# Feed-forward signs packed two to a float16 and decoded on chip, with a reordered last stage and ramp

**Profiler page.** How to read it: one execution, slowest core, us unless ns; L and a number is a source line. 1 busy time by engine, 2 the same in 40 slices (tenths; PEclk the granted TensorE clock), 3 DMA queues, 4 the chain that set the end, 5 groups by cost and what they waited for, 6 DMA issues and landing times.

```text
span 4390.3 us, 63962 instructions; the slowest of 8 cores (4383.9 to 4390.3 us)
## 1 busy us (share of the span) xinstructions
PE 4217.3 (96%) x21106; PEld 1965.6 (45%) x21470; DVE 2610.4 (59%) x2608; ACT 2764.1 (63%) x2805; POOL 757.5 (17%) x370
## 2 busy tenths in 40 slices
PE   5999999999999999999999999999998799999998
PEld 3544444444444444444444444444433344444444
DVE  6746666666666666666666766666567233333333
ACT  3557887878778787877878887778888111111110
POOL 0110110001000101000000001001000544444443
PEclk9999999999999999999999999999999999999999
DMA  8823332233333333333333333332233222222221
GB/s 265 277 104 130 109 116 104 101 119 121 127 115 112 112 128 107 123 133 124 116 105 118 118 128 115 119 118 100 82 121 110 77 92 77 96 92 77 96 86 45
DMA packets 176135, 506.49 MB, mean 115 GB/s; under 512 B 80464, under 2 KB 84560, under 8 KB 152144
## 3 DMA queue, kind: packets, MB, share of 16 engines
q1 hardware_dynamic: 165024, 468.78, 31.2%
q10 hardware_dynamic: 10800, 33.58, 1.9%
HBM read 422.63 MB, written 79.69 MB: 114 GB/s over the span
## 4 chain that ended last, share of the span: by engine, by line
PE 91%; ACT 3%; DVE 2%; issue 2%; DMA 1%; POOL 1%; ACTq 1%; DVEq 0%; SPq 0%; another core or an unknown queue 0%; POOLq 0%
PE pj L531 30%; PE psA L610 19%; PE avb L649 18%; PE psA L729 10%; PE pj L759 7%; PE avb L759 3%; ACT pT L1159 3%; DVE aT L1045 1%; PE mc L665 1%; PE mc L743 1%; PE mc L696 1%; PE mc L683 1%; ACTq L1076 0%; PE mc L688 0%; DVE tre L972 0%
## 5 line engine op out<-in xcount | busy, mean ns | idle before, releaser
L1159 ACT ACTIVATE pT<-psA,negc 128x1024 bf16<-128x1024 f32 x2048 | 2253.2, 1116 | 554.7 <-PE psA L610 531.4
L531 PE MATMUL pj<-xc,WT 128*128 128x512 bf16 x6144 | 1654.7, 379 | 2.5
L610 PE MATMUL psA<-qT,kT 128*128 128x512 bf16 x3973 | 1191.7, 379 | 24.3 <-ACT pT L1159 15.4
L649 PE MATMUL avb<-pT,vh 128*128 128x512 bf16 x3926 | 1161.8, 379 | 7.3 <-ACT pT L1159 0.4
L531 PEld LDWEIGHTS pj<-xc,WT 128*128 128x128 bf16 x6144 | 597.2, 98 | 706.6 <-issue 3.8
L972 DVE TENSOR_TENSOR tre<-pT 128x4096 bf16<-128x4096 bf16 x256 | 598.4, 2338 | 184.3 <-ACT pT L1159 183.4
L649 PEld LDWEIGHTS avb<-pT,vh 128*128 128x128 bf16 x4096 | 399.0, 98 | 487.3 <-issue 8.8
L955 DVE RECIPROCAL rec<-mc 128x512 f32<-128x512 f32 x128 | 429.7, 3357 | 275.9 <-PE mc L696 262.0
L610 PEld LDWEIGHTS psA<-qT,kT 128*128 128x128 bf16 x4096 | 373.7, 98 | 454.8 <-issue 95.4
L469 POOL TENSOR_TENSOR sq<-qT 128x512 bf16<-128x512 bf16 x128 | 165.8, 1295 | 1840.2 <-ACT qT L1099 1840.2
L729 PE MATMUL psA<-woT,oc 128*128 128x512 bf16 x1985 | 447.7, 381 | 21.2 <-DVE xf L1035 17.9
(11 more groups left out here) (100 smaller groups left out, 2556.7 us busy)
## 6 DMA issues: line engine op xcount, KB each, us to landing
xc<-s_xn SPq DMA_DIRECT2D x112, 2048.0 KB, 9.5
xr<-x SPq DMA_DIRECT2D x32, 1024.0 KB, 8.0
xf<-x SPq DMA_DIRECT2D x32, 1024.0 KB, 4.8
out<-xf ACTq DMA_DIRECT2D x32, 1024.0 KB, 3.9
s_xn<-xc SPq DMA_DIRECT2D x32, 512.0 KB, 8.2
s_o<-ostg SPq DMA_DIRECT2D x128, 128.0 KB, 3.8
wst<-wot SPq DMA_DIRECT2D x16, 1024.0 KB, 5.7
wst<-fw SPq DMA_DIRECT2D x16, 1024.0 KB, 6.8
```

The costliest lines, as they stand in the source:

```text
L531: ins = pe.matmul(pj[G % 2].ap(), WT[p][h % 2][:, ic * 128:(ic + 1) * 128], xv[:, :, ic, :], start=(ic == 0), stop=(ic == NCH - 1), skip_g ...
L610: ins = pe.matmul(psA[U % 2][:, j * 512:(j + 1) * 512], kT[h % 3][:, kt * 128:(kt + 1) * 128], qT[h % 2][:, qc * 512:(qc + 1) * 512], star ...
L649: ins = pe.matmul(avb.ap(), vh[h % 3][:, kt * 128:(kt + 1) * 128], pT[HF % 3][:, (kt % 16) * 512:(kt % 16 + 1) * 512], start=(kt == 0), st ...
L1159: act.activation(pT[HF % 3][:, (U % 8) * 1024:(U % 8 + 1) * 1024], psA[U % 2].ap(), AF.Exp, bias=negc[h % 2][:, 2:3]).then_inc(S("exd"), 1)
```

**Timings so far.**

| | before |
|---|---|
| time, median of 3 runs | 4394.25 us |
| time of the profiled execution | 4391.89 us |
| its span | 4390.3 us |
| TensorE matmuls busy | 4217.3 us (96%) |
| VectorE busy | 2610.4 us (59%) |
| ScalarE busy | 2764.1 us (63%) |
| GpSimd busy | 757.5 us (17%) |

**Task.**

```python
# x: (8, 4096, 2048), 16 heads of 128, LoRA rank 16 on q, k, v, o
xn = layernorm(x)
q, k, v = lora_linear(xn, Wq, ...), lora_linear(xn, Wk, ...), lora_linear(xn, Wv, ...)
attn = softmax(q @ k.T * SCALE) @ v                    # per head
attn_out = lora_linear(attn, Wo, bo, Bo, Ao)

a = sign(layernorm(xn) * gamma + beta)                 # -1, 0 or 1
signed_w = sign(weight - mean(weight, axis=1))         # (2048 outputs, 2048 inputs)
ffn_out = (a @ signed_w.T + bias) * alpha
return x + attn_out + ffn_out
```

**Change tried.** The feed-forward weight's signs of two outputs are packed into one float16, 2047 times the sign of output n + 1024 plus the sign of output n (`PACK`). The transposed weight has half the columns, so a row tile has 32 feed-forward matmuls instead of 64. The 16 blocks of inputs are summed in three parts (6, 5 and 5 blocks), each in a bank of its own. ScalarE copies the first part, VectorE adds up the other two, rounds the sum over 2047 (`ROUND` is added and taken away) to get the high outputs' sum, subtracts it to get the low one and adds that to the tile; GpSimd scales and adds the high half. Input signs become float16, and ScalarE copies them from PSUM instead of VectorE. On TensorE parts of the feed-forward alternate with quarters of the next tile's projection, and the transposes of tile t+1 stand among them. In the ramp x is loaded first, the biases come as one array, and transposes, low-rank products and casts are in another order.

```diff
+PACK = 2047.0
+ROUND = 12582912.0
...
-    s_sw = nc.dram_tensor("s_sw", [128, NCH, D], FP8, kind="Internal")
+    s_sw = nc.dram_tensor("s_sw", [128, NCH // 2, D], F16, kind="Internal")
...
-            blk.append(("f", nf, 0))
...
+        if h in (4, 5, 7, 8, 10, 11, 13, 14):
+            blk += [("f", nf, 0), ("f", nf + 1, 0)]
+            nf += 2
...
+    THIRDS = (range(0, 6), range(6, 11), range(11, 16))
...
+            def high_out(t, cg):
+                n = 2 * t + cg
+                cols = slice(1024 + 512 * cg, 1536 + 512 * cg)
+                pool.wait_ge(S("hn"), n + 1)
+                if n == 0:
+                    pool.wait_ge(S("mcm"), len(mcn))
+                if n > 0:
+                    pool.wait_ge(S("ph"), n)
+                pool.tensor_tensor(yh.ap(), hn[n % 2].ap(), al_bc[:, cols], ALU.mult).then_inc(S("py"), 1)
+                pool.wait_ge(S("py"), n + 1)
+                pool.wait_ge(S("oe"), 2 * t + 2)
+                pool.tensor_tensor(xf[t % 4][:, cols], xf[t % 4][:, cols], yh.ap(), ALU.add).then_inc(S("ph"), 1)
+            scale_u(0)
+            add_rest(0)
+            scale_u(1)
+            add_rest(1)
+            for t in range(NT):
+                if t + 2 < NT:
+                    scale_u(t + 2)
+                high_out(t, 0)
+                if t + 2 < NT:
+                    add_rest(t + 2)
+                high_out(t, 1)
...
+            turn_x(0, 0)
+            turn_x(0, 1)
+            turn_x(1, 0)
+            turn_x(1, 1)
             w_low(0, 0)
             w_low(0, 1)
-            for s in range(4):
-                turn_x(s, 0)
-                turn_x(s, 1)
-                if s < 2:
-                    w_low(s + 1, 0)
-                    w_low(s + 1, 1)
+            turn_x(2, 0)
+            turn_x(2, 1)
+            w_low(1, 0)
+            w_low(1, 1)
+            turn_x(3, 0)
+            turn_x(3, 1)
+            w_low(2, 0)
+            w_low(2, 1)
             for c in range(NQC):
                 xv = xc[c % 2].ap().rearrange("p (t c n) -> p t c n", c=NCH, n=128)
                 pe.wait_ge(S("tevX"), 8 * c + 8)
                 for i in range(96):
...
-                    pt = mc.ap().bitcast(BF16)
+                    pe.wait_ge(S("mg"), 2 * a + 1 + b)
+                    pt = mc.ap().bitcast(F16)
                     for i in range(8):
-                        ins = pe.transpose(pt[:, i * 128:(i + 1) * 128], sg[:, (8 * b + i) * 128:(8 * b + i + 1) * 128],
-                                           ident.ap())
+                        ins = pe.transpose(pt[:, i * 128:(i + 1) * 128], sgh[:, (8 * b + i) * 128:(8 * b + i + 1) * 128],
+                                           identh.ap())
                 if kind == "vt":
...
-            def project_out(t, hf):
-                F = 2 * t + hf
-                if F == 0:
+            def project_out(t, q):
+                hf, og = divmod(q, 2)
+                if t == 0 and q == 0:
                     pe.wait_ge(S("ld_wo"), 16)
-                if F < 2:
                     pe.wait_ge(S("exd"), NU)
-                if F >= 2:
-                    pe.wait_ge(S("oe"), F - 1)
-                if hf == 0:
+                if t > 0 and og == 0:
+                    pe.wait_ge(S("oe"), 2 * t + hf - 1)
+                if q == 0:
                     pe.wait_ge(S(f"ld_oc{t % 3}"), 16 * (t // 3 + 1))
-                for og in range(2):
-                    col = hf * 1024 + og * 512
-                    for ic in range(NCH):
-                        ins = pe.matmul(psA[hf][:, og * 512:(og + 1) * 512], oc[t % 3][:, ic * 128:(ic + 1) * 128],
-                                        woT[:, ic * D + col:ic * D + col + 512],
-                                        start=(ic == 0), stop=(ic == NCH - 1), skip_group_check=True)
+                col = q * 512
+                for ic in range(NCH):
+                    ins = pe.matmul(psA[hf][:, og * 512:(og + 1) * 512], oc[t % 3][:, ic * 128:(ic + 1) * 128],
+                                    woT[:, ic * D + col:ic * D + col + 512],
+                                    start=(ic == 0), stop=(ic == NCH - 1), skip_group_check=True)
                 ins.then_inc(S("om"), 1)
-            def turn_a(t):
+            def turn_a(t, hf):
                 pe.wait_ge(S("sgn"), t + 1)
-                for hf in range(2):
-                    if t == 0 and hf == 0:
-                        pe.wait_ge(S("mce"), len(mcn))
-                    if 2 * t + hf > 0:
-                        pe.wait_ge(S("tevA"), 2 * t + hf)
-                    pt = mc.ap().bitcast(BF16)
-                    for j in range(8):
-                        ins = pe.transpose(pt[:, j * 128:(j + 1) * 128],
-                                           abf[:, (8 * hf + j) * 128:(8 * hf + j + 1) * 128], ident.ap())
-                    ins.then_inc(S("trA"), 1)
+                if t == 0 and hf == 0:
+                    pe.wait_ge(S("mce"), len(mcn))
+                if 2 * t + hf > 0:
+                    pe.wait_ge(S("tevA"), 2 * t + hf)
+                pt = mc.ap().bitcast(BF16)
+                for j in range(8):
+                    ins = pe.transpose(pt[:, j * 128:(j + 1) * 128],
+                                       abf[:, (8 * hf + j) * 128:(8 * hf + j + 1) * 128], ident.ap())
+                ins.then_inc(S("trA"), 1)
             swv = swT.ap().rearrange("p (b c n) -> p b c n", c=NCH, n=128)
-            def feed(t):
-                pe.wait_ge(S("tevA"), 2 * t + 2)
-                if t == 0:
+            def feed(t, n):
+                cg, k = divmod(n, 3)
+                Fg = 6 * t + n
+                if n == 0:
+                    pe.wait_ge(S("tevA"), 2 * t + 2)
+                if Fg == 0:
                     pe.wait_ge(S("ld_sw"), 16)
                     pe.wait_ge(S("ave"), LAST + 1)
-                for og in range(4):
-                    Fg = 4 * t + og
-                    if Fg >= 3:
-                        pe.wait_ge(S("fe"), Fg - 2)
-                    for ic in range(NCH):
-                        ins = pe.matmul(fbank[Fg % 3].ap(), aT[t % 2][:, ic * 128:(ic + 1) * 128],
-                                        swv[:, 4 * og:4 * og + 4, ic, :],
-                                        start=(ic == 0), stop=(ic == NCH - 1), skip_group_check=True)
-                    ins.then_inc(S("fm"), 1)
+                if Fg >= 3:
+                    pe.wait_ge(S("fd" if k else "fc"), Fg - 2 if k else Fg // 3)
+                ics = THIRDS[k]
+                for ic in ics:
+                    ins = pe.matmul(fbank[k].ap(), aT[t % 2][:, ic * 128:(ic + 1) * 128],
+                                    swv[:, 4 * cg:4 * cg + 4, ic, :],
+                                    start=(ic == ics[0]), stop=(ic == ics[-1]), skip_group_check=True)
+                ins.then_inc(S("fm"), 1)
             project_out(0, 0)
             project_out(0, 1)
+            project_out(0, 2)
+            turn_a(0, 0)
+            project_out(0, 3)
+            turn_a(0, 1)
             for t in range(NT):
-                if t + 1 < NT:
+                more = t + 1 < NT
+                if more:
                     project_out(t + 1, 0)
-                turn_a(t)
-                if t + 1 < NT:
+                feed(t, 0)
+                feed(t, 1)
+                if more:
+                    turn_a(t + 1, 0)
                     project_out(t + 1, 1)
-                feed(t)
+                feed(t, 2)
+                if more:
+                    turn_a(t + 1, 1)
+                    project_out(t + 1, 2)
+                feed(t, 3)
+                feed(t, 4)
+                if more:
+                    project_out(t + 1, 3)
+                feed(t, 5)
...
+            def pack(pair, k):
+                half = slice(k * 1024, (k + 1) * 1024)
+                dve.wait_ge(S("fsg"), 4 * pair + 3 + k)
+                dve.scalar_tensor_tensor(sgh[:, half], wst[:, half], PACK, sgh[:, half], ALU.mult,
+                                         ALU.add).then_inc(S("mg"), 1)
...
-            def evict_a(t, hf):
-                if hf == 0 and t >= 2:
-                    dve.wait_ge(S("fm"), 4 * (t - 1))
-                if t == 0 and hf == 0:
-                    dve.wait_ge(S("tree"), LAST + 1)
-                dve.wait_ge(S("trA"), 2 * t + hf + 1)
-                dve.tensor_copy(aT[t % 2][:, hf * 1024:(hf + 1) * 1024], mc.ap().bitcast(BF16),
-                                saturate=False).then_inc(S("tevA"), 1)
-            def feed_out(t, og):
-                Fg = 4 * t + og
-                cols = slice(og * 512, (og + 1) * 512)
+            def decode(t, n):
+                cg, k = divmod(n, 3)
+                Fg = 6 * t + n
+                c = 2 * t + cg
+                h, l = hi[c % 2], lo[c % 2]
+                ps = fbank[k]
+                if k == 0:
+                    dve.wait_ge(S("fc"), c + 1)
+                    if c == 0:
+                        dve.wait_ge(S("cstp"), 2)
```

(96 more changed lines are left out.)

**Outcome.** Change in run time: -3.1%.

The changed kernel takes 4261.5 us, 4394 us before, which is 3.0% less; the ratio on record is 0.9686 (95% interval 0.9637 to 0.9734). The median over all of its five executions is 4748.99 us, since three had dies with a lower granted clock; only the others are compared. It is 157 us slower than the forecast of 4105 us.

A forecast was written before the change was run, and what follows sets the result against it. TensorE was taken to bound the last stage. From 4394 us, 257, 7 and 11 (full, first, last tiles), 7 (weight transposes) and 10 (ramp) came off and 2 (tail) was added: about 4105 us, range 4080 to 4150.

The forecast's parts named there:

- halving its feed-forward matmuls: Last stage, TensorE: 96 wide matmuls a tile instead of 128, 20.7 us instead of 27.6 us.
- The strongest rival: Float16 matmuls in four passes instead of one add 3 x 221 us, to about 4770 us; slower by over 2%: 0.02.
- The 43.9 us of waits for the copied signs: Last stage: TensorE's 29 waits for the copy of transposed signs aT go, as transposes stand between quarters of other work.
- nine small operations per half tile: Last stage, VectorE: each at most 0.69 us, some 15 us a tile, under TensorE's 21.6 us.
- 30 full tiles: Last stage: each falls from 30.16 us to 21.6 us, saving 30 x 8.6 = 257 us.
- The tail: End of the kernel: grows by 2 us, as decoding follows the last matmul.
- The stretch ahead of the last stage: Before the last stage: about 10 us back from loading x first, some 7 us from half the 256 weight transposes.
- The first and the last tile: Last stage: the first saves about 7 us, the last about 11 us through halved feed-forward and its waits.
- The mild rival: GpSimd 20% slower beside a busier VectorE: tile 22.5 to 23 us, time 4140 us; no chance of its own given.
- idle 17.88 us at the start of the stage: Start of the last stage: TensorE's idle time behind the first signs was to stay.
- The ramp: Kernel start: TensorE first waited 25.2 us for BB; loading x first gives back about 10 us, the rest being loads.
- halved weight transposes: Outside the last stage: half of the 256 weight transposes go, saving some 7 us.

**Why the prediction was right in direction and wrong in size.**

**What was right.** The last stage was bound by TensorE, and halving its feed-forward matmuls made the kernel faster: 4394 to 4261.5 us. Float16 matmuls run at the pace of the others, as assumed: 16 output projections start 3.45 us before the next group, and five float16 ones 1.08 us before theirs, 0.216 us each in both. The strongest rival, four passes for float16, is out. The 43.9 us of waits for the copied signs went too; the transposes were spread out and ScalarE took over their copies, and which of the two did it wasn't tried.

**What failed, and it is the main cause of the miss.** The prediction priced VectorE's nine small operations per half tile at no more than 0.69 us each, some 15 us a tile, and concluded that VectorE stays below TensorE's 21.6 us. It took 26.5 us, waiting for no other engine's results. The work was near the forecast, 16.4 us a tile where GpSimd's long passes were gone, and the price of a step beside them was not. The first decoding step, a 128x512 operation from SBUF to SBUF, took 4.73 us (median) instead of 0.41 us, because it starts just after a 128x2048 pass of GpSimd and stands still until that pass ends. Twice a tile that is some 8 us over the price. The multiplication by alpha (1.57 us) and the addition to the tile (1.50 us) wait in the same way behind GpSimd's 128x512 steps and add some 3 us a tile. With this step reading its sum from PSUM instead, it took 0.68 us and the kernel 4123.8 us, 138 us less. With GpSimd's three long passes reduced to 8 columns and VectorE's instructions untouched, the step took 0.42 us, a tile 21.6 us and the kernel 4108 us, against the 4105 us forecast, though the multiplication and the addition still took 1.57 and 1.47 us. So it is the wait behind the long passes that mattered. With the passes cut into quarters and their work unchanged, the step took 1.48 us and the kernel 4164.4 us.

**The same in the sum.** Each of 30 full tiles was to take 21.6 us and took 26.5: 30 x 4.87 = 146 us of the 157 us missed. The tail is another 5 us: from the last matmul to the end it took 13.4 us (6.7 before), where 2 us more were forecast. VectorE decodes the last tile at 7.5 us a half, while TensorE waits. The stretch ahead of the last stage gave back 12.8 us (its first matmul starts at 3379.3 instead of 3392.1 us), 17 forecast: 4 us. The first and the last tile, and one tile that took 30.5 us, weren't looked into; some 2 us are left for them.

**The mild rival named the right pair with a wrong price.** It let GpSimd become 20% slower beside a busier VectorE, 4140 us. GpSimd's passes hardly grew (4.5 to 4.9 us); its whole work came to 21.0 us a tile where 18.5 were forecast, still under 21.6. It is VectorE that waited, for whole instructions, and a waiting VectorE held TensorE's banks. The last stage before couldn't price that meeting: VectorE's 0.69 us for `xf<-xf,tf`, both inputs in SBUF, was measured with GpSimd idle, and the steps that ran beside GpSimd's passes read PSUM. But the attention stage before shows it, in single rows and not in means (start, length):

```profile
732.51 2.28 DVE L972 TENSOR_TENSOR tre<-pT 128x4096 bf16<-128x4096 bf16 x1
732.60 3.10 POOL L469 TENSOR_TENSOR sq<-kT 128x512 bf16<-128x512 bf16 x1 [6.62 <-ACT kT L1102]
...
734.90 1.88 DVE L975 TENSOR_TENSOR tre<-tre 128x2048 bf16<-128x2048 bf16 x1
```

GpSimd's step, 1.04 us in the median, starts 0.1 us after VectorE's addition of two SBUF inputs and ends 0.9 us after that one's end. VectorE's next addition, 1.23 us in the median, then ends 1.1 us after GpSimd's. The question that was not asked is which of the new operations have all their operands in SBUF, and what GpSimd does at that moment.

In the Trainium skill, "SBUF — State Buffer", section "Who interferes with whom", a VectorE instruction in a 2-port mode (one that also uses the ports shared with GpSimd) contends with GpSimd, as does one with two SBUF inputs where GpSimd reads SBUF, and whoever issues first keeps the shared port pair for the whole instruction. The runs agree: the decoding step's time follows the length of the GpSimd instruction (4.73 us, 1.48 us, and 0.42 us without one), and the wait goes when the input comes from PSUM. The same page's "SBUF: two separate sides" calls it an exclusive lock and not a split of bandwidth, which fits the quarters. The first decoding step has one SBUF input and writes SBUF. No run here shows its mode, but 0.41 us against 0.68 us with the input in PSUM fits a faster one.

**The clock.** In the changed kernel's last stage TensorE's granted clock averaged 0.96 (1.00 before), from 3510 to 4200 us. After one wait of 3.02 us five float16 matmuls lasted 2.29 us, and the granted clock of these 3 us was 0.51, the lower level of 1.2 GHz; after another wait of 3.03 us they lasted 1.24 us at 1.00, 2.4 GHz. That is a consequence and not a cause: VectorE, which set the pace, never waited for TensorE there, and with the decoding step on PSUM TensorE hardly waited and its clock was 1.00.

**A right number for another reason.** The forecast kept TensorE's idle 17.88 us at the start of the stage and put it down to the first signs. But in the trace before that wait ends with VectorE's addition to the tile, which had itself waited 27.5 us for GpSimd's constant row. In the changed kernel TensorE idles 17.29 us there, and this time it is for the signs.

**The ramp.** It was to give back about 10 us and the halved weight transposes 7. The first 25 us wait, for the cast of the low-rank matrix, is now one of 13.8 us for the first normalized tile, and the first wide projection matmul starts 15.5 us earlier. By the first attention scores 8.3 us are left of it (263.5 instead of 271.8 us), and the middle stage adds 4.5 us. How much of those 4.5 us is the halved transposes of the weight's signs wasn't tried by itself.

**What to carry to other kernels.**

When work moves to VectorE beside a busy GpSimd, price each new step by where its operands lie. A step with one input in PSUM cost its own 0.68 us here; one from SBUF cost up to the length of a whole GpSimd instruction, 4.7 us. Reading an existing PSUM sum instead of its SBUF copy was worth 3.2% for one changed operand and the wait that guards its bank. Look for such a step in the profile as a small operation whose mean is several times that of its equals and whose end follows another engine's end. In a trace from before the change, look at a group's longest single instruction, not at its mean, wherever the two engines overlap.

**What the hardware showed that wasn't expected.**

- An SBUF-to-SBUF scalar operation of 128x512 float32 takes 0.41 us alone and the one from PSUM 0.68 us. The slower form gave the faster kernel.
- Shorter GpSimd instructions cut VectorE's wait but raised GpSimd's own time, from 4.95 to 6.47 us for the gamma pass, though only to 4.96 from 4.53 us for the beta pass, which runs beside steps on PSUM. So each new instruction can lose its turn to a VectorE step in SBUF.
- Both engines lose when short steps in SBUF follow each other on both: GpSimd's scaling took 1.79 us when it started just after a VectorE step of 0.69 us, and 1.27 us when it started first, in the kernel whose decoding step reads PSUM. VectorE's multiplication by alpha, started while that scaling ran, took 1.57 us, while the same form of step took 0.69 us in the kernel before.
